# Edge rows, row search and 49 counting groups in the mixer's phase, a layer norm by statistics instructions, and 32 late scatters fewer

**Profile.** The page is one execution under the profiler, slowest core; times in us unless marked ns, Lnnn a source line. Parts: engine busy times, 40 slices in busy tenths (PEclk is TensorE's granted clock), DMA queues, the critical chain, the costliest instruction groups (busy, mean ns, idle before and its releaser), DMA issues. The chain is left out here.

```text
span 3339.6 us, 53295 instructions
## 1 busy us (share of the span) xinstructions
PE 2315.5 (69%) x16355; PEld 1723.9 (52%) x16355; DVE 1994.6 (60%) x4155; ACT 928.9 (28%) x1597; POOL 2075.4 (62%) x2093
## 2 busy tenths in 40 slices
PE   0688504368888888888886797707777777777773
PEld 0344303246655566556554575606566666666663
DVE  7555479978888888888884124712444333334345
ACT  0344200043333333333331112203222222222222
POOL 0111056047777777777771777767777777777773
PEclk9999755579999999999998898558888888888887
DMA  8100245021111111111112421121222222222223
GB/s 288 34 0 0 53 146 37 0 33 40 37 37 40 37 32 38 40 40 37 38 38 52 109 63 39 7 61 31 39 41 35 41 42 42 42 42 42 42 35 43
DMA packets 191491, 157.81 MB, mean 47 GB/s; under 512 B 95630, under 2 KB 165002, under 8 KB 191133
## 3 DMA queue, kind: packets, MB, share of 16 engines
q1 hardware_dynamic: 114301, 103.11, 11.7%
q0 software_dynamic: 67776, 43.36, 8.6%
q10 hardware_dynamic: 9216, 8.58, 0.9%
HBM read 122.74 MB, written 40.20 MB: 49 GB/s over the span
## 5 line engine op out<-in xcount | busy, mean ns | idle before, releaser
L960 POOL DMA_INDIRECT router_src_sorted<-edge_src,edge_place x736 | 819.1, 1113 | 257.9 <-issue 238.6
L1563 POOL DMA_INDIRECT gather_rows<-router_table,gather_index x800 | 769.9, 962 | 244.7 <-issue 243.6
L1169 PE MATMUL ps_sums<-x_parts,counts 128*128 128x512 f16 x2450 | 631.1, 397 | 1.7 <-DVE sums L1072 1.7
L1596 PE MATMUL ps_hidden<-x1n_cols,w_sb 128*128 128x256 f32 (+1 forms) x1600 | 400.5, 415 | 302.1 <-ACT hidden L1632 296.2
L1596 PEld LDWEIGHTS ps_hidden<-x1n_cols,w_sb 128*128 128x128 f32 x1600 | 334.9, 215 | 364.0 <-ACT hidden L1632 305.2
L1120 ACT CAST counts<-ps_counts 128x800 f16<-128x800 f32 x400 | 329.8, 825 | 505.7 <-PE ps_counts L1157 503.4
L1169 PEld LDWEIGHTS ps_sums<-x_parts,counts 128*128 128x128 f16 x2450 | 313.6, 142 | 152.9 <-issue 31.3
L960 POOL DMA_INDIRECT router_src_sorted<-attention x288 | 286.4, 994 | 158.0 <-issue 93.7
L1683 DVE TENSOR_TENSOR slot_scores<-node_rows,slot_mask 128x328 f32<-128x328 f32 (+1 forms) x25 | 12.3, 493 | 590.1 <-DMA node_rows<-router_rows_sorted,router_starts 590.1
L1611 PE MATMUL ps_expert_out<-w_sb,hidden 128*128 128x256 f32 x1568 | 356.1, 380 | 0.0
L1157 PE MATMUL ps_counts<-high_onehot,low_onehot 128*128 128x100 bf16 x3200 | 224.7, 216 | 182.2 <-DVE high_onehot L62 179.1
(11 more groups left out here) (299 smaller groups left out, 3760.0 us busy)
## 6 DMA issues: line engine op xcount, KB each, us to landing
dst_low_spread<-router_dst_low SPq DMA_DIRECT2D x128, 256.0 KB
gather_rows<-router_table,gather_index POOLq DMA_INDIRECT x800
router_src_sorted<-edge_src,edge_place POOLq DMA_INDIRECT x736
router_rows_sorted<-gather_rows SPq DMA_DIRECT2D x50, 160.0 KB, 3.5
neighbour_sum<-sums SPq DMA_DIRECT2D x50, 128.0 KB, 2.7
xn_table<-x_rows SPq DMA_DIRECT2D x7, 896.0 KB
x_rows<-x_padded ACTq DMA_DIRECT2D x7, 896.0 KB, 14.0
neigh_rows<-neighbour_sum SPq DMA_DIRECT2D x49, 128.0 KB, 2.1
```

The source lines that it names most:

```text
L960: nc.gpsimd.indirect_dma_start(SL, bass.IndirectOffsetOnAxis(ap=at_, axis=0), what, None, bounds_check=CHUNKS * ROWS - 1, oob_is_err=False ...
L1169: mm = nc.tensor.matmul(pm[:, j, :], at[:, q, :, j * HB + k], xhl[:, k, :], start=k == 0, stop=k == NB - 1)
L1563: nc.gpsimd.indirect_dma_start(row_buf[:, q, j, :], None, TAB, bass.IndirectOffsetOnAxis(ap=ix[:, c, j:j + 1], axis=0)).then_inc(got[q], 16)
L1596: mm = nc.tensor.matmul(phid[:, g % 4, (t % 2) * W * P:(t % 2) * W * P + n], w1s[:, k, t // FT, (t % FT) * P:(t % FT + 1) * P], XT[:, k, m ...
```

**Old kernel.**

| stretch (us of the profiled execution) | what runs | us |
|---|---|---|
| 0 to 104 | loads, layer norm | 104.0 |
| 104 to 380 | the mixer's 49 blocks | 276.0 |
| 398 to 509.7 | row search, edge rows | 111.7 |
| 509.7 to 678.2 | 128 counting groups, starts, slots | 168.5 |
| whole span | | 3339.6 |

**Reference program.**

```python
def reference(x, src, dst, ..., L0_ffn_edge_index):
    edge_index = jnp.stack([src, dst])
    xn = _layernorm(x, axis=-1)
    x = x + _L0_gnn_ref(xn, edge_index, W, b) + _L0_mix_ref(xn[None], w_qkv, w_out, b_out)[0]
    return x + _L0_ffn_ref(_layernorm(x, axis=-1)[None], ..., L0_ffn_edge_index)[0]

def _L0_gnn_ref(x, adjacency, W, b):
    neigh_mean = segment_sum(x[src], dst) / maximum(degree, 1)
    out = relu(concatenate([x, neigh_mean]) @ W + b)
    return out / norm(out)

def _L0_mix_ref(x, w_qkv, w_out, b_out):          # 8 heads of 64
    q, k, v = split(x @ w_qkv.T)
    k, v = instance_norm(k), instance_norm(v)     # per head
    dots = einsum("bhnd,bhne->bhde", k, v)
    return (einsum("bhnd,bhde->bhne", q, dots) / N) @ w_out.T + b_out

def _L0_ffn_ref(x, ..., edge_index):              # 131072 router edges
    h = x @ W_gat
    e = leaky_relu(a_src[src] + a_dst[dst]); alpha = softmax of e over the edges of a dst
    scores = mean over heads of layernorm(segment_sum(h[src] * alpha, dst) + b_gat)
    w = softmax(top 2 of 4 scores)
    return sum over experts of g[e] * (gelu(x @ W1[e] + b1[e]) @ W2[e] + b2[e])
```

**Modification.** The split of the router's edges, their turn by TensorE, the row search with its run gathers, and the first 49 of the 128 counting groups are done in the mixer's phase: the edge rows ahead of the layer norm, one counting group in each block's step, the coarse counts four to a step from step 2, and the fine counts two to a step from step 17. The sorted list is copied and turned to floats ahead of the layer norm. The layer norm takes mean and variance from the statistics instructions for all blocks, then one root, then one instruction for each block. Buffers of the mixer share memory with the edge rows (`work`). The loops of VectorE and POOL over the blocks are written out. The second phase keeps 79 groups. EARLY is 96, so POOL scatters 768 columns in the third phase and 256 in the node phase.

```diff
@@ -181,36 +181,53 @@
 
         UP, DOWN = 1024.0, 2048.0
 
-        EARLY, J = 92, 8
+        EARLY, J = 96, 8
...
+            work = sb(st, "work", [P, 7 * RT])
+            en = work[:, 0:2 * RT].bitcast(I32).rearrange("p (k c t) -> p k c t", k=2, t=P)
+            ep = work[:, 2 * RT:3 * RT].bitcast(I32).rearrange("p (c t) -> p c t", t=P)
+            ef = work[:, 3 * RT:7 * RT].rearrange("p (k c t) -> p k c t", k=4, t=P)
+            ks, kvsq, vs, xs, xu = two(2 * RT, INNER), two(3 * RT, 2 * INNER), two(5 * RT, INNER), two(6 * RT, D), two(6 * RT + 2 * D, D)
...
             @block.sync
             def _(sp):
-                sp.dma_start(re[:, :, :], edges.rearrange("k (p t) -> p k t", p=P)).then_inc(e_in, 16)
...
+                full_e = (ET - 1) * P
+                for a, t in ((src, SRC), (dst, DST)):
+                    sp.dma_start(t[0:full_e, 0].rearrange("(a b) -> a b", b=P), a[0:full_e].rearrange("(a b) -> a b", b=P)).then_inc(list_pad, 16)
...
-                sp.wait_ge(pad_in, 16 * 8)
+                sp.wait_ge(list_pad, 16 * 6)
                 for k, t in ((0, SRC), (1, DST)):
...
+                sp.wait_ge(o["parts"], 1)
                 for k, t in ((0, RSRC), (1, RDST)):
-                    sp.dma_start(t.rearrange("(p t) c -> p (t c)", p=P), re[:, k, :]).then_inc(e_out, 16)
-                sp.wait_ge(e_out, 32)
+                    sp.dma_start(t.rearrange("(c t p) o -> t c (p o)", p=P, c=TC), en[:, k, :, :]).then_inc(e_out, 16)
+                sp.dma_start(RDL.rearrange("(c t p) -> t c p", p=P, c=TC), lob[:, :, :]).then_inc(o["tabs"], 16)
+                sp.wait_ge(l_ok, 2)
+                sp.wait_ge(tail_ok, 2)
+                for k, t in ((0, SRCF), (1, DSTF)):
+                    sp.dma_start(t[0:ET * P, :].rearrange("(p t) c -> p (t c)", p=P), eif[:, k, :]).then_inc(l_out, 16)
...
+                nc.gpsimd.iota(dcol[:, :], pattern=[[P, NB]], base=0, channel_multiplier=1, allow_small_or_imprecise_dtypes=True).then_inc(s["iota"], 1)
+
+                def run(b):
+                    if b == 0:
+                        pool.wait_ge(s["off"], 1)
+                        pool.wait_ge(wt_ok, 6)
+                    if b >= 4:
+                        pool.wait_ge(s["fine"], b - 3)
+                    nc.gpsimd.indirect_dma_start(runs[:, b % 4, :], None, DSTF[0:ET * P, :],
...
+                    if t < NB:
+                        stage(t, t % 2, t // 2)
+                    if t >= 2:
+                        keep(t - 2, t % 2, (t - 2) // 2)
+                    for b in runs_at(t - SEARCH + 1):
+                        run(b)
 
             @block.vector
...
+                dve.wait_ge(o["in"], 32)
+                olink(TS(en[:, 0, :, :], en[:, 0, :, :], float(N - 1), None, ALU.min))
...
+                olink(TT(ef[:, 1, :, :], ef[:, 1, :, :], ef[:, 2, :, :], ALU.add))
...
+                dve.sem_inc(o["parts"], 1)
+                dve.wait_ge(l_in, 32)
+                for k in range(2):
+                    nc.vector.tensor_copy(eif[:, k, :], ei[:, k, :]).then_inc(l_ok, 1)
                 for c in range(NC):
-                    xc = X[:, c * C:(c + 1) * C, :]
                     dve.wait_ge(x_in[c], 16 if c < NC - 1 else 32)
-                    link(nc.vector.tensor_reduce(lnm[:, c, :], xc, AX, ALU.add))
...
+                    for b in range(c * C, (c + 1) * C):
+                        nc.vector.bn_stats(bst[:, b, :], X[:, b, :]).then_inc(ln_st, 1)
+                dve.wait_ge(ln_st, NB)
+                for b in range(NB):
+                    nc.vector.bn_aggr(bmv[:, b, :], bst[:, b, :]).then_inc(ln_mv, 1)
+                dve.wait_ge(ln_mv, NB)
+                TS(lns[:, 0, :], bmv[:, :, 1], LN_EPS, None, ALU.add).then_inc(ln_var_ok, 1)
+                dve.wait_ge(ln_std_ok, 1)
+                link(nc.vector.reciprocal(lns[:, 2, :], lns[:, 1, :]))
+                for b in range(NB):
+                    TS(X[:, b, :], X[:, b, :], bmv[:, b, 0:1], lns[:, 2, b:b + 1], ALU.subtract, ALU.mult).then_inc(ln_ok, 1)
...
@@ -373,12 +462,52 @@
                         hold(dve, low_ok, b - 1)
                     nc.vector.scalar_tensor_tensor(out=xu[:, q, :], in0=xs[:, q, :], scalar=UP, in1=xp[:, q, 0:D], op0=ALU.mult, op1=ALU.subtract).then_inc(rest_ok, 1)
 
-                steps(dve, [(3, scale_k), (0, rest), (2, variances)], NB)
+                def count(g):
+                    if g >= 2:
+                        dve.wait_ge(o["cnt"], g - 1)
+                    one_hot(nc, dlo[:, g % 2, :, :], loc[:, g * J:(g + 1) * J, :], iob[:, :]).then_inc(o["oh"], 1)
+                    one_hot(nc, dhi[:, g % 2, :, :], hic[:, g * J:(g + 1) * J, :], iob[:, 0:HB]).then_inc(o["oh"], 1)
+
+                slink = chain(dve, s["ch"], 0, None)
+
+                def search(t):
+                    if t == 2:
+                        dve.wait_ge(s["iota"], 1)
+                        dve.wait_ge(wt_ok, 6)
+                    for b in range(4 * (t - 2), min(4 * (t - 1), NB)):
+                        if b >= 0:
+                            slink(TS(junk[:, 0:KEYS], kall[:, :], dcol[:, b:b + 1], 0.0, ALU.is_lt, ALU.add, accum_out=coarse[:, b:b + 1]))
+                    if t == SEARCH - 2:
+                        slink(TS(offf[:, :], coarse[:, :], -1.0, 0.0, ALU.add, ALU.max))
+                        slink(TS(offf[:, :], offf[:, :], float(RUN), None, ALU.mult))
+                        nc.vector.tensor_copy(offi[:, :], offf[:, :]).then_inc(s["off"], 1)
+                    for b in runs_at(t - SEARCH):
+                        dve.wait_ge(run_in[b % 4], 16 * (b // 4 + 1))
+                        TS(junk[:, :], runs[:, b % 4, :], dcol[:, b:b + 1], 0.0, ALU.is_lt, ALU.add, accum_out=fine[:, b:b + 1]).then_inc(s["fine"], 1)
...
+                for t in range(NB + 3):
+                    if 0 <= t - 3:
+                        scale_k(t - 3, (t - 3) % 2, (t - 3) // 2)
+                    if t < NB:
+                        rest(t, t % 2, t // 2)
+                    if 0 <= t - 2 < NB:
+                        variances(t - 2, t % 2, (t - 2) // 2)
+                    if t < NB:
+                        count(t)
+                    search(t)
                 dve.wait_ge(dots_ok, NB)
...
+                for to in (sic, hic, loc):
+                    for c in range(0, TC, 4):
+                        act.wait_ge(o["pt_ok"], n + 1)
...
+                act.wait_ge(ln_var_ok, 1)
+                nc.scalar.activation(lns[:, 1, :], lns[:, 0, :], ACT.Sqrt).then_inc(ln_std_ok, 1)
+                act.wait_ge(e_out, 32)
...
@@ -494,7 +647,13 @@
                                               start=False, stop=True, skip_group_check=True)
                     mm.then_inc(dots_ok, 1)
 
-                steps(pe, [(4, product), (2, kv), (0, turn)], NB)
+                def count(g, q, m):
+                    hold(pe, o["oh"], g * 2 + 2)
+                    for j in range(J):
+                        mm = nc.tensor.matmul(pcn[:, 0:NB], dlo[:, q, j, :], dhi[:, q, j, 0:NB], start=False, stop=True, skip_group_check=True)
+                    mm.then_inc(o["cnt"], 1)
+
+                steps(pe, [(4, product), (2, kv), (0, turn), (1, count)], NB)
                 pe.wait_ge(dd_ok, 2)
...
                 def onehots(g, q, sem_):
-                    one_hot(nc, dlo[:, q, :, :], loc[:, bass.ds(g * J, J), :], iob[:, :]).then_inc(sem_, 1)
-                    one_hot(nc, dhi[:, q, :, :], hic[:, bass.ds(g * J, J), :], iob[:, 0:HB]).then_inc(sem_, 1)
+                    one_hot(nc, dlo[:, q, :, :], loc[:, bass.ds(g * J + NB * J, J), :], iob[:, :]).then_inc(sem_, 1)
+                    one_hot(nc, dhi[:, q, :, :], hic[:, bass.ds(g * J + NB * J, J), :], iob[:, 0:HB]).then_inc(sem_, 1)
...
-                steps(dve, [(0, count)], NG)
-                dve.wait_ge(o["cnt"], NG)
+                steps(dve, [(0, count)], NG2)
...
```

More of the change, by code:

```diff
@@ L190, in build @@
         xhl = sb(gst, "x_parts", [P, NB, 2 * D], F16)
+        PLACE = 0.25
+        NG = RT // J
+        TC = RT // P
+        RUN = 512
+        KEYS = ET * P // RUN
+        assert NG * J == RT and TC * P == RT and (J + 1) * NB <= 512
+        assert KEYS * RUN == ET * P and KEYS <= 512
+        sic = sb(gst, "edge_src", [P, RT], I32)
+        hic = sb(gst, "edge_dst_high", [P, RT, 2], BF16)
+        loc = sb(gst, "edge_dst_low", [P, RT, 2], BF16)
+        rs = sb(gst, "row_starts", [P, NB])
+        rsi = sb(gst, "row_starts_int", [P, NB], I32)
+        cst = ExitStack()
+        pcn = ps(cst, "ps_node_counts", [P, 512])
+        prs, pk = pcn[:, 256:384].rearrange("p (a b) -> p a b", b=64), pcn[:, 64:64 + KEYS]
         with ExitStack() as st:
-            sq = sb(st, "squares", [P, C, D])
             X = sb(st, "x_rows", [P, NB, D])
-            lnm = sb(st, "ln_mean", [P, NC, C])
-            lnv = sb(st, "ln_var", [P, NC, C])
-            lns = sb(st, "ln_std", [P, NC, C])
+            bst = sb(st, "ln_stats_x", [P, NB, 6])
```

(100 more changed lines are left out.)

173 lines of the change are left out of this document (51 added, 122 removed).

**Forecast.** No engine is full in the stretches that change: a loop sets the mixer's blocks, then VectorE alone sets the end. Terms: -157 + 75 - 7 - 40 = -129, so 3210 us; no range, but a slower case of about 3370 us.

**After the run.** Faster: a run takes 4.4% less time than it did.

The changed kernel takes 3194.95 us (median of 4 runs, 3185.85 to 3196.39) and the kernel before, beside it, 3339.57 us (4 runs, 3338.72 to 3341.27). The ratio is 0.9561, with a 95% interval of 0.9542 to 0.9579: 144.6 us less. Its profiled execution has a span of 3192.5 us, 147.1 less than before, at a granted clock of 0.851.

The account below looks back on a forecast made before the run.

Parts of the forecast that it names:

- What is removed: Behind the mixer: search and edge rows lose 109 us of 111.7, 49 counting groups 48 us; together 157.
- What the blocks pay: Mixer's blocks: added one-hots and counts lengthen them by some 60 us, plus 15 for lower clock or late run gathers.
- about half of each added time: Mixer's blocks: the loop spans two blocks, so about half lengthens a block while VectorE has room, more where it gets full.
- The clock: TensorE in the mixer's blocks: a lower clock shares a 15 us allowance with run gathers that come late.
- the 15 us: Mixer's blocks: allowance added to some 60 us, for a lower clock or run gathers that come late.
- The slower case: Mixer's blocks: TensorE, waiting for VectorE, falls to clock 0.52, its 238 us double, kernel about 3370 us; no chance given.
- The start: Before the mixer's blocks: shorter layer norm, but edge rows and list ahead of it; 7 us less, an estimate.
- The scatters: Node phase: 32 fewer on POOL give 42 us, room for about 40; 46 us more in the sums phase cost nothing.
- the sum: Whole kernel: -157 + 75 - 7 - 40 = -129 us, so 3210 us.

**Why the prediction was right in its total, and where its terms were off.**

The change gained 144.6 us, 3339.57 to 3194.95; the prediction was 129 less, 3210. The main cause of the gain is that row search, edge rows and 49 counting groups left a stretch in which VectorE and its waits alone set the end, and went into the mixer's blocks, where VectorE had been busy 139 of 274 us. Search and edge rows took 112.2 us between the phases before, and 0.5 now; the counting stretch fell from 122.8 to 73.9. The blocks gave back 67.6 of those 160.6 us. The late scatters, fewer by 32, made up another 38.2 us.

- **What is removed: 109 us of search and edge rows, 48 of counting. Right.** The traces show 111.7 and 48.9. With the search put behind the blocks again it took 98.8 us by itself, and the kernel 3240.45.
- **What the blocks pay: 75 us. Near in sum (67.6), but not by its reason, and in part by luck.** The prediction took about half of each added time as lengthening, whatever the work: 60 us, and 15 for the clock or for late gathers. By that rule the counting groups' 1.0 us a block would cost some 25 us; alone they cost 1.7 (275.7 against 274.0). The search alone cost 29.0 (303.0), and both together 67.6. So the price isn't a share of the added time. Nearly half of what the two cost together was TensorE's clock: the same matmuls for k, v and the products took 2 us longer than before with the counts alone, 13 with the search alone, and 32 with both. Both pieces stand on VectorE between the variances and the scaled k. In a block with coarse counts the root that ScalarE had ready at 117.91 us was taken up at 121.15, and TensorE stood idle for 1.5 to 4 us at a time, while VectorE had 80.5 us of idle time left at another place, before the rest of x. With the same work put there, ahead of the variances, the blocks took 291.5 us, 17.5 more than before the change.
- **The clock: part of the 15 us. The right danger, but undersized.** TensorE's granted clock, 1.00 in the blocks before, was 0.89 after: in every second block over long stretches of the loop it fell to 0.50 after an idle time of 1.5 to 4 us, and was full again within 3 to 7 us. With idle time filled by matmuls on zeros the blocks took 321.6 us instead of 341.6 at a clock of 0.98, though TensorE had 73 us more to do. So the clock cost at least 20 us in that execution, and the 32 us by which the same matmuls were slower are an estimate of the whole. In another execution of the same blocks they were 16 us slower, the blocks took 327.7 us, and the filled ones are only 6 us below that. The gathers weren't late: VectorE stood idle 0.9 us before all 49 fine counts. The slower case, a clock of 0.52 throughout and 3370 us, didn't come: TensorE was busy 277.7 of 341.6 us, and each time the clock came back.
- **The start: 7 us less. Right (6.8), but an estimate without a sum, so its closeness is luck.** It is the difference of two terms of about 40. With the layer norm of before put back in the kernel whose counting and search stand ahead of the variances, the first turn came at 142.0 us instead of 97.4. So the new layer norm was worth 44.6 us, and the edge rows and the list, put ahead of it, cost 37 to 38 (142.0 against 104.8 before); VectorE waited 30.5 us there for the list to arrive.
- **The scatters: 40 us less. Right.** The node phase went from 395.6 to 357.4 us, as GpSimd's scatters end it; with four groups of eight given back to it alone it took 394.8. In the third phase the 32 cost nothing: 1149.0 and 1148.8 us.
- **Left out: the end of the mixer's phase, 7.5 us less.** Before, it waited from 388.97 to 397.58 us for stores of the list as floats (the last was issued at 380.37 and took 16.0 to land); they are now made ahead of the layer norm. With the 7.4 us that the blocks cost less than said, and 2.7 of the search, this is most of the 18 us between the sum and the traces' difference.

What stays open: how the 50.1 us that the other order saves divide between wait and clock as causes. In TensorE's rows they are 28.5 us less for the same matmuls and 19.7 less waiting for scaled k and one-hots. But both fell in one run, and fewer idle stretches also mean fewer falls of the clock; the two weren't tried apart. Nor was it tried why the counting groups alone cost almost nothing at a place where the search costs 29 us.

**What to carry to other kernels.**

Work can be hidden in a loop in which its engine isn't full, but its price depends on where it stands in that engine's order: put it where the engine waits anyway, not between a result and its use. Here one place in the order was worth 50 us of the blocks in the executions compared (36 against the quickest execution of the changed kernel's blocks), more than the counting groups gained by being moved at all (about 6, or some 20 by that quickest one). Read the price of several moved pieces together and singly, since 29.0 and 1.7 us became 67.6. And compare stretches that weren't touched: after two edits elsewhere the third phase, with the same code, took 35 and 36 us longer.

**What the runs showed of the hardware.**

- **A loop whose instructions are loaded again.** With counting and search moved one place the third phase, whose code is the same, took 1185.0 us instead of 1148.8. VectorE had a gap of 2.7 to 3.1 us with no wait, once in about 92 us (23.2 us in 800), and an instruction queue (q14) moved 49 packets in those 800 us instead of 11. TensorE waited 133.9 us for the one-hots there instead of 119.0. With the layer norm of before in that kernel, and nothing of the third phase changed, gap and packets were gone and the phase took 1149.7 us. Without the counting groups in the mixer it was 1184.1, with gaps of 3.4 to 3.8 us and 115 packets on that queue in the whole kernel, where the changed kernel has 64. So it isn't the work in the blocks that decides, and where the loop lies in its program is the likely cause; the edits ahead of it point to that, but the loop alone was never moved. The Trainium skill, "Runtime: NRT & Kernel Launch", section "Instruction fetch mechanics", says that a taken branch to a target outside the pages held forces a load before execution goes on; the gap once in each round and the added packets agree. It gives this as one reason why kernels prefer full unrolling where possible, and no run here tried that for the third phase.
- **The same blocks at two clocks.** Two executions with the same code up to there took 341.6 us at 0.89 and 327.7 at 0.94. Whether an idle stretch of TensorE brings the clock down differs from one execution to the next: from 150 to 200 us the clock was 0.83 in the one and 1.00 in the other. The changed kernel's runs spread over 10.5 us where those of before, with a full clock in the blocks, spread over 2.6. The Trainium skill, "TensorE: Matmul & The Clock Gate", Part 1, says of a kernel's start that the number of matmuls that run at the low clock varies from run to run; these two traces show the same of falls inside a loop.
- **Statistics instructions.** For a block of 256 they take 416 ns, the aggregation 149 and the normalization 403, 0.97 us in all, where the five passes of before take 2.02 us each for seven blocks, 1.44 us a block (five groups of 14.1 to 14.2 us for the 49 blocks):

```profile
L419 DVE BATCH_NORM_STATS2 ln_stats_x<-x_rows 128x6 f32<-128x256 f32 x49 | 16.1, 416 | 0.0
L428 DVE TENSOR_SCALAR x_rows<-x_rows,ln_mean_var_x,ln_std 128x256 f32<-128x256 f32 x49 | 16.1, 403 | 0.0
L422 DVE BATCH_NORM_AGGREGATE ln_mean_var_x<-ln_stats_x 128x2 f32<-128x6 f32 x49 | 3.3, 149 | 0.0
```
